# Nine of the first eighteen adjacency tiles issued from ScalarE's DMA queue

## The chip, the cores and the metric

The kernel runs on all eight cores of one Trainium2 chip. Each core runs the same program on its own rotation of the inputs. The metric is the device time in microseconds of the slowest core. Lower is better.

## The reference

```python
# N = 4096 nodes, 256 features, adj is 4096 x 4096 fp32
h = max(layernorm(x), 0)
h = (h @ W1.T + b1) @ W2.T + b2                 # 256 -> 128 -> 256
A = adj + eye;  r = A.sum(axis=1) ** -0.5
x = x + (r[:, None] * A * r[None, :]) @ h       # layer 0
h = max(layernorm(x), 0)
d = adj.sum(axis=1) ** -0.5
x = x + relu(((d[:, None] * adj * d[None, :]) @ h) @ W + b)   # layer 1
```

Nothing is small here but the weights: adj is 64 MiB, x is 4 MiB, all in fp32.

## The kernel before

The nodes are split into eight groups of 512. A tile `t r c` is the block of adj between row group r and column group c. It is 128 partitions by 4 by 512 fp32, one MiB, in 128 rows of 8 KiB. Group 7 (`OWN`) is the core's own share of the result. Every core computes all of layer 0 and the 512 rows of layer 1 that are its own. So every core reads all 64 tiles, and 13 of them twice, since the SBUF has 18 slots: 13 named `tiles` and 5 named `more_tiles`.

All work is written out in step lists, one for each engine: `PE_ORDER` (L49), `DVE_ORDER` (L61), `ACT_ORDER` (L77), `POOL_ORDER` and `LOAD_ORDER` (L94). An engine takes its steps strictly in the order of its list, and semaphores join the lists. The steps that matter here:

- `x g` (L358) loads the 512 KiB of features of group g, in 128 rows of 4 KiB. There are three buffers for x. So `x 3` waits until `sq 0` on ScalarE is done with buffer 0, `x 4` waits for `sq 1`, and so on (the wait is at L357). The wait stands in SyncE's own stream, and all loads behind it wait too.
- `weights` (L360, L361) loads W1 (128 rows of 1 KiB) and b1 (128 rows of 4 bytes).
- `t r c k` (L383) loads a tile into slot k. The first load of a slot waits for nothing. A later one waits until the readers of the slot's last content are done (L380, L382).
- `mean g` (L486, L487) on VectorE waits for x of group g. `relu0 g` (L641) on ScalarE waits for `mean g`, and `turn g` (L726) on TensorE waits for `relu0 g`. Then come `turned0 g` (L654) on ScalarE, `hidden g` (L772) on TensorE, `ucopy g` (L657) and `sq g` (L646) on ScalarE.
- `sum r c` (L495 for the first of a row group, L498 and L499 for the others) on VectorE adds tile (r, c) to the row sum of row group r, and waits for the tile. When all eight are added, `fold r` (L505) and `deg r` (L812, TensorE) give the degrees, and `scaleU r` (L553) gives the scaled operand U of group r.
- `row`, `erow` and `col` steps (all L735, 32 matmuls each) multiply a tile by U. The first of them, `col 0 0`, needs U of group 0, and that needs the whole of row group 0. All that TensorE does before it is `turn`, `hidden` and `deg 0`.

The beginning of the lists:

```
LOAD   x 0, weights, t 0 7, x 1, t 0 4, t 0 3, x 2, t 0 6, t 0 1, x 3, t 0 5, t 0 0, t 0 2, x 4, t 3 0, t 1 6,
       x 5, t 7 0, t 1 3, t 1 1, t 6 0, x 6, t 1 0, t 1 5, t 1 4, t 4 0, t 1 2 (second use of a slot), ...
DVE    sum 0 7, mean 0, mean 1, mean 2, sum 0 4, sum 0 1, sum 0 5, sum 0 0, mean 3, sum 0 3, mean 4, sum 0 2,
       mean 5, sum 0 6, fold 0, degA 0, d0 0, sum 1 1, mean 6, scaleU 0, ...
ACT    relu0 0, turned0 0, sq 0, relu0 1, ucopy 0, turned0 1, sq 1, ucopy 1, relu0 2, turned0 2, sq 2, relu0 3,
       ucopy 2, turned0 3, relu0 4, ucopy 3, turned0 4, sq 3, ...
PE     turn 0, hidden 0, ..., turn 4, hidden 4, deg 0, turn 5, hidden 5, col 0 0, erow 1 0, ...
```

(The slot number at the end of each `t` is left out in this extract.)

Of the kernel before, what the change touches and what calls it, by code (L numbers as in the profile page):

```python
# [24 lines left out]
SLOTS, MORE_SLOTS = 13, 5  # L25
# [81 lines left out]
def steps_of(text):  # L107
    return [tuple(int(w) if w.isdigit() else w for w in step.split()) for step in text.replace("\n", ",").split(",")
            if step.strip()]


def build_program():
    nc = bass.Bass("TRN2", target_bir_lowering=False, dynamic_dma_scratch_size=1024)
    adj = nc.dram_tensor("adj", [GROUPS, GROUPS, P, QB, GN], F32, kind="ExternalInput").ap()
# [11 lines left out]
    loads = steps_of(LOAD_ORDER)  # L126
# [24 lines left out]
    for n, load in enumerate(loads):  # L151
        if load[0] == "t":
            _, r, c, k = load
            loaded[k] += 1
            stays.setdefault((r, c), []).append((k, loaded[k]))
            fill[k, loaded[k]] = (r, c, len(stays[r, c]) == 1)
# [7 lines left out]
    def readers(r, c, first):  # L164

        only = len(stays[r, c]) == 1
        early = [step for step in (("ones", r, c), ("row", r, c), ("erow", r, c), ("sum", r, c)) if step in nth]
        late = [("col", r, c)] if ("col", r, c) in nth else []
        late += [("late", r)] if c == OWN else []
        late += [("own", c)] if r == OWN else []  # L170
        return (early if first else []) + (late if only or not first else [])
# [5 lines left out]
    with ExitStack() as ctx:  # L177
# [3 lines left out]
        def sem(name):  # L181
            return ctx.enter_context(nc.semaphore(name))
# [44 lines left out]
        slot_in = [sem(f"slot_in{k}") for k in range(SLOTS + MORE_SLOTS)]  # L227
# [65 lines left out]
        def slot(k):  # L293
            return tiles[k] if k < SLOTS else more_tiles[k - SLOTS]

        def early_x(g):
            return xs[:, g % X_RING]
# [47 lines left out]
        def wait_by_itself(engine, r, half):  # L345

            for step in by_itself[r][-1:]:
                engine.wait_ge(ecopy_ok if step[0] == "ecopy" else eadd_ok, 2 * nth[step] + half - 1)

        @block.sync  # L350
        def _(sp):
            fills = [0] * (SLOTS + MORE_SLOTS)
            for load in loads:
                kind = load[0]
                if kind == "x":
                    if load[1] >= X_RING:
                        sp.wait_ge(sq_ok, load[1] - X_RING + 1)  # L357
                    sp.dma_start(early_x(load[1]), x[load[1]]).then_inc(x_in[load[1]], 16)  # L358
                if kind == "weights":
                    sp.dma_start(W1s[:, :, :], W1t).then_inc(weights_in, 16)  # L360
                    sp.dma_start(b1s[:, :], b1).then_inc(weights_in, 16)  # L361
                if kind == "more":
                    sp.dma_start(W2s[:, :], W2t).then_inc(weights_late, 16)
                    sp.dma_start(Wl1s[:, :, :], Wl1).then_inc(weights_late, 16)
                    sp.dma_start(b2s[:, :], b2.to_broadcast([P, DF])).then_inc(weights_late, 16)
                    sp.dma_start(bl1s[:, :], bl1.to_broadcast([P, DF])).then_inc(weights_late, 16)
                if kind == "xa":
                    i = END_OF[load[1]]
                    if i < X_RING:
                        sp.wait_ge(sq_ok, max(q for q in range(GROUPS) if q % X_RING == i) + 1)  # L370
                    if i >= X_RING:
                        sp.wait_ge(h1_ok, i - X_RING + 1)
                    sp.dma_start(xs[:, i % X_RING], x[load[1]]).then_inc(x_again[i % X_RING], 16)
                if kind == "t":
                    _, r, c, k = load
                    fills[k] += 1
                    if fills[k] > 1:
                        for step in readers(*fill[k, fills[k] - 1]):
                            if step[0] in UNITS:
                                sp.wait_ge(unit_ps, unit_of[step] + 2)  # L380
                            else:
                                sp.wait_ge(sum_ok, nth[step])  # L382
                    sp.dma_start(slot(k)[:, :, :], adj[r, c]).then_inc(slot_in[k], 16)  # L383
            for b in range(QB):
                sp.wait_ge(res_ok, b + 1)
                sp.dma_start(out[b], hY[:, 1, b]).then_inc(out_st, 16)
            sp.wait_ge(out_st, 16 * QB)
# [236 lines left out]
        def _(act):  # L624
            def more_slots_used():

                act.wait_ge(unit_ps, more_units)
                act.wait_ge(sum_ok, more_sums)

            started = []  # L630
            for step in act_steps:
                kind, g = step[0], step[-1] if len(step) == 1 else step[1]
# [26 lines left out]
                if kind == "acc":  # L659
                    act.wait_ge(degree_ps, g + 1)  # L660
                    act.wait_ge(degA_ok, g + 1)
                    k = 2 * (g % 2)
                    nc.scalar.activation(acc[:, blocks(g)].rearrange("p (k b) n -> p k (b n)", k=2),
                                         ps[:, k:k + 2, 0:2 * UW], ACT.Copy).then_inc(acc_ok, 1)
                if kind == "ecopy":
                    r, c = step[1:]
# [245 lines left out]
```

## Time and profile before

| | |
|---|---|
| time, median of 3 runs | 389.61 us (389.5 to 390.01) |
| profiled execution, span of the slowest core (5) | 384.4 us |
| spans of the eight cores | 380.3 to 384.4 us |
| TensorE matmul busy | 345.5 us, 90% of the span |
| VectorE / ScalarE / GpSimd busy | 205.4 / 107.2 / 92.2 us |
| read from HBM by a core | 89.92 MB |
| DMA queue in use | one, SyncE's |

The profile gives the profiled execution no own time beside its span. The span counts from the first to the last instruction of the slowest core, and the median of the timed runs is 5.2 us above it. The page cuts the span into 40 slices of 9.6 us and gives for each the busy tenths of every engine and what the DMA engines moved. In the first six to seven slices TensorE is partly idle, and from the seventh on it is full to the end.

### The profile page before, as it was taken

How to read it: one execution, taken by the hardware profiler on the slowest of the kernel's cores; microseconds unless marked ns; L12 is line 12 of the kernel's file. 1: busy time of each engine (PE TensorE's matmuls, PEld its weight loads, DVE VectorE, ACT ScalarE, POOL GpSimd, SP SyncE). 2: the span in 40 equal slices, each digit the busy share in tenths (PEclk: the TensorE clock that was granted, in tenths of full speed). 3: DMA queues.
4: the chain of work that ended last, by engine and by line, in shares of the span. 5: the costliest groups of instructions: out<-in, count | busy, mean ns of one | idle time of the engine just before them, and what ended most of it. 6: DMA issues, size and time to landing. Idle time of an engine off the chain costs nothing.

```text
span 384.4 us, 7383 instructions; the slowest of 8 cores (380.3 to 384.4 us)
## 1 busy us (share of the span) xinstructions
PE 345.5 (90%) x2610; PEld 330.5 (86%) x2610; DVE 205.4 (53%) x385; ACT 107.2 (28%) x232; POOL 92.2 (24%) x98
## 2 busy tenths in 40 slices
PE   0176887999998999999999999999899999999994
PEld 0165777999998999999999999999799998988883
DVE  0456744694674486457463542202454687878624
ACT  0375643331530000000000000014004486785820
POOL 1031003102202200301203021000925564866410
PEclk9999999999998999999999999999999999999999
DMA  6999999999999999999999984336475051140001
GB/s 179 330 335 335 343 335 344 337 338 335 319 328 345 332 304 328 315 286 303 341 333 344 364 248 140 128 111 203 181 238 202 13 208 55 58 165 2 0 0 58
DMA packets 14869, 90.93 MB, mean 237 GB/s; under 512 B 1776, under 2 KB 2800, under 8 KB 4976
## 3 DMA queue, kind: packets, MB, share of 16 engines
q1 hardware_dynamic: 14832, 90.45, 70.0%
q8 instruction: 22, 0.36, 0.4%
q14 instruction: 15, 0.12, 0.1%
HBM read 89.92 MB, written 0.52 MB: 235 GB/s over the span
## 4 chain that ended last, share of the span: by engine, by line
PE 85%; DMA 5%; ACT 3%; DVE 3%; issue 3%; SPq 0%; DVEq 0%; ACTq 0%
PE ps L735 58%; PE ps L772 6%; PE ps L873 4%; PE ps L871 4%; PE ps L872 4%; PE ps L855 4%; PE ps L726 3%; DMA more_tiles<-adj 3%; DMA tiles<-adj 2%; PE ps L812 1%; ACT hY L641 1%; ACT turned L654 1%; PE ps L842 1%; DVE rsum L499 1%; DVE rsum L498 1%
## 5 line engine op out<-in xcount | busy, mean ns | idle before, releaser
L735 PE MATMUL ps<-U,tiles 128*128 128x129 f32 (+1 forms) x1696 | 198.2, 277 | 2.5 <-DVE acc L569 1.8
L735 PEld LDWEIGHTS ps<-U,tiles 128*128 128x128 f32 x1696 | 194.9, 193 | 3.3 <-issue 3.0
L679 ACT ACTIVATE hi<-tiles 128x1024 fp32r<-128x1024 f32 x16 | 16.6, 1051 | 153.2 <-PE ps L735 143.2
L569 DVE TENSOR_TENSOR acc<-acc,ps 128x258 f32<-128x258 f32 x56 | 23.2, 422 | 64.6 <-PE ps L735 64.5
L418 POOL TENSOR_TENSOR power<-degree,half_neg 128x4 f32<-128x4 f32 x8 | 8.1, 1008 | 152.6 <-DVE degree L519 152.6
L735 PE MATMUL ps<-U,more_tiles 128*128 128x129 f32 (+1 forms) x352 | 41.1, 275 | 0.0
L735 PEld LDWEIGHTS ps<-U,more_tiles 128*128 128x128 f32 x352 | 40.2, 191 | 0.2
L726 PE MATMUL ps<-ident,hY 128*128 128x128 f32 x64 | 13.7, 386 | 24.7 <-ACT hY L641 21.8
L726 PEld LDWEIGHTS ps<-ident,hY 128*128 128x128 f32 x64 | 11.2, 203 | 25.8 <-issue 25.8
L772 PE MATMUL ps<-W1s,turned 128*128 128x128 f32 x128 | 26.4, 391 | 5.3 <-ACT turned L654 5.3
L772 PEld LDWEIGHTS ps<-W1s,turned 128*128 128x128 f32 x128 | 24.7, 296 | 7.6 <-issue 7.6
L498 DVE TENSOR_TENSOR rsum<-rsum,tiles 128x1024 f32<-128x1024 f32 x19 | 23.2, 1222 | 6.5 <-DMA tiles<-adj 5.9
L871 PE MATMUL ps<-hi,Yparts 128*128 128x512 f32 x64 | 25.6, 400 | 0.0
L434 POOL TENSOR_TENSOR low<-tiles,hi 128x1024 fp32r<-128x1024 f32 x6 | 15.3, 2547 | 41.8 <-PE ps L735 37.1
L873 PE MATMUL ps<-low,Yparts 128*128 128x512 f32 x64 | 24.9, 390 | 0.0
L872 PE MATMUL ps<-hi,Yparts 128*128 128x512 f32 x64 | 24.9, 389 | 0.0
L499 DVE TENSOR_TENSOR rsum<-rsum,tiles 128x1024 f32<-128x1024 f32 x19 | 23.3, 1225 | 2.0
L447 POOL TENSOR_TENSOR xs<-xs,rsum 128x1024 f32<-128x1024 f32 x8 | 19.0, 2376 | 11.5 <-ACT rsum L689 11.5
L689 ACT ACTIVATE rsum<-b2s,ds 128x256 f32<-128x256 f32 x32 | 13.6, 496 | 28.7 <-POOL ds L441 28.7
L529 DVE TENSOR_TENSOR acc<-acc,ps 128x260 f32<-128x260 f32 x22 | 9.2, 424 | 17.2 <-PE ps L735 17.0
L591 DVE SCALAR_TENSOR_TENSOR xs<-ps,U,xs 128x256 f32<-128x256 f32 x32 | 13.7, 479 | 6.0 <-PE ps L855 5.5
L705 ACT ACTIVATE hY<-xs,ln_bias,ln_scale 128x256 f32<-128x256 f32 x32 | 16.5, 588 | 0.0
(70 smaller groups left out, 337.1 us busy)
## 6 DMA issues: line engine op xcount, KB each, us to landing
tiles<-adj SPq DMA_DIRECT2D x64, 1024.0 KB, 9.6
more_tiles<-adj SPq DMA_DIRECT2D x13, 1024.0 KB, 9.8
xs<-x SPq DMA_DIRECT2D x16, 512.0 KB, 7.5
out<-hY SPq DMA_DIRECT2D x4, 128.0 KB, 1.7
Wl1s<-Wl SPq DMA_DIRECT2D x1, 256.0 KB, 6.4
W1s<-W1t SPq DMA_DIRECT2D x1, 128.0 KB, 3.3
W2s<-W2t SPq DMA_DIRECT2D x1, 128.0 KB, 6.2
b2s<-b SPq DMA_DIRECT2D x1, 128.0 KB, 6.2
```

Of the source, the lines that this page charges most:

```text
L447: nc.gpsimd.tensor_tensor(xs[:, i % X_RING], xs[:, i % X_RING], bias2, ALU.add).then_inc(x_b2, 1)
L498: then(nc.vector.tensor_tensor(rsum[:, :, :], rsum[:, :, :], tile[:, 0:2], ALU.add))
L499: last = nc.vector.tensor_tensor(rsum[:, :, :], rsum[:, :, :], tile[:, 2:4], ALU.add)
L569: nc.vector.tensor_tensor(acc[:, at, 0:COL_ONE], acc[:, at, 0:COL_ONE], ps[:, 4 + half, 0:2 * UW].rearrange("p (b n) -> p b n", b=2)[:, :, ...
L679: nc.scalar.activation(hi[:, place], half_tile(stay[0], half)[0], ACT.Copy).then_inc(hi_ok, 1)
L705: last = nc.scalar.activation(hY[:, i % 2, b], xs[:, i % X_RING, b], ACT.Relu, bias=ln_bias[:, i % 2, b:b + 1], scale=ln_scale[:, i % 2, b ...
L726: last = nc.tensor.transpose(ps[:, bank, at:at + P], src[:, 2 * half + b, f * P:(f + 1) * P], ident[:, :])
L735: last = nc.tensor.matmul(ps[:, bank, b * UW + cols.start:b * UW + cols.stop], tile[:, j, at:at + P], operand(j), start=opens and b == 0 a ...
L772: last = nc.tensor.matmul(ps[:, BANK_H, b * HID:(b + 1) * HID], turned[:, b // 2, at:at + P], W1s[:, f], start=f == 0, stop=f == KF - 1)
L871: nc.tensor.matmul(ps[:, f, :], Yhi, high[:, j], start=first, stop=False)
L872: nc.tensor.matmul(ps[:, f, :], Ylo, high[:, j], start=False, stop=False)
L873: last = nc.tensor.matmul(ps[:, f, :], Yhi, low_half[:, j], start=False, stop=final)
```

## The change

```diff
+        by_act = [load for load in loads if load[0] == "t"][1:SLOTS + MORE_SLOTS:2]
+
         @block.sync
         def _(sp):
...
-                    sp.dma_start(slot(k)[:, :, :], adj[r, c]).then_inc(slot_in[k], 16)
+                    if load not in by_act:
+                        sp.dma_start(slot(k)[:, :, :], adj[r, c]).then_inc(slot_in[k], 16)
...
+            for _, r, c, k in by_act:
+                act.dma_start(slot(k)[:, :, :], adj[r, c]).then_inc(slot_in[k], 16)
             started = []
             for step in act_steps:
```

`by_act` holds (0,4), (0,6), (0,5), (0,2), (1,6), (1,3), (6,0), (1,5) and (4,0). All of them are first loads of their slots, so ScalarE issues them with no wait, ahead of its first step. SyncE keeps (0,7), (0,3), (0,1), (0,0), (3,0), (7,0), (1,1), (1,0) and (1,4), all loads of x and the weights, and every later tile. The step lists and all waits stay as they are, and so do the bytes moved.

## Rows read from the trace of the kernel before

**Rows 1.** The page's head and its line of busy time by engine.

```profile
span 384.4 us, 7383 instructions; the slowest of 8 cores (380.3 to 384.4 us)
...
PE 345.5 (90%) x2610; PEld 330.5 (86%) x2610; DVE 205.4 (53%) x385; ACT 107.2 (28%) x232; POOL 92.2 (24%) x98
```

**Rows 2.** The page's 40 slices of 9.6 us: TensorE, DMA engines, GB/s.

```profile
PE   0176887999998999999999999999899999999994
...
DMA  6999999999999999999999984336475051140001
GB/s 179 330 335 335 343 335 344 337 338 335 319 328 345 332 304 328 315 286 303 341 333 344 364 248 140 128 111 203 181 238 202 13 208 55 58 165 2 0 0 58
```

**Rows 3.** Busy time by stretch: length, engines, clock, DMA share, GB/s (last).

```profile
0.00:10.00 10.00, 0.00 (x0) 0.00 (x0) 0.00 (x0) 0.00 (x0) 1.10 (x11) 1.00 0.65 184
10.00:20.00 10.00, 1.94 (x8) 1.57 (x8) 3.85 (x5) 3.58 (x6) 0.00 (x0) 1.00 1.01 336
20.00:30.00 10.00, 7.35 (x32) 6.74 (x33) 6.29 (x6) 7.74 (x24) 3.25 (x2) 1.00 0.99 331
30.00:40.00 10.00, 6.21 (x28) 5.58 (x28) 6.47 (x7) 5.64 (x18) 1.20 (x2) 1.00 1.00 332
40.00:50.00 10.00, 7.28 (x32) 6.37 (x32) 7.23 (x8) 5.56 (x12) 0.00 (x0) 1.00 1.01 345
50.00:60.00 10.00, 8.01 (x36) 7.59 (x37) 3.64 (x8) 5.34 (x15) 1.01 (x1) 1.00 1.00 336
60.00:70.00 10.00, 9.16 (x53) 8.79 (x52) 3.88 (x6) 5.35 (x15) 3.41 (x5) 1.00 1.01 349
```

**Rows 4.** The same view of three single microseconds near the start.

```profile
4.00:5.00 1.00, 0.00 (x0) 0.00 (x0) 0.00 (x0) 0.00 (x0) 0.00 (x0) 1.00 0.48 96
5.00:6.00 1.00, 0.00 (x0) 0.00 (x0) 0.00 (x0) 0.00 (x0) 0.00 (x0) 1.00 0.68 83
6.00:7.00 1.00, 0.00 (x0) 0.00 (x0) 0.00 (x0) 0.00 (x0) 0.00 (x0) 1.00 0.59 156
```

**Rows 5.** Issue to landing of `b1` (L361, issued at 2.0).

```profile
DMA to landing us min/median/max: 6.7/6.7/6.7
```

**Rows 6.** Issue to landing of `x 0` (L358, issued at 1.1).

```profile
DMA to landing us min/median/max: 3.6/3.6/3.6
```

**Rows 7.** The chain that ended last, in order of time: start, us, what.

```profile
2.42 9.67 DMA more_tiles<-adj
...
65.72 8.16 PE ps L735 x64
...
105.81 7.79 DMA tiles<-adj
```

**Rows 8.** Timeline, VectorE: start, us, instruction, [idle before it <- what ended it].

```profile
12.20 1.23 DVE L495 TENSOR_TENSOR rsum<-more_tiles 128x1024 f32<-128x1024 f32 x1 [12.20 <-DMA more_tiles<-adj]
...
21.26 1.22 DVE L486 TENSOR_REDUCE xsum<-xs 128x4 f32<-128x1024 f32 x1 [5.00 <-DMA xs<-x]
...
27.34 1.23 DVE L498 TENSOR_TENSOR rsum<-rsum,more_tiles 128x1024 f32<-128x1024 f32 x1 [2.02 <-DMA more_tiles<-adj]
...
35.76 1.22 DVE L498 TENSOR_TENSOR rsum<-rsum,tiles 128x1024 f32<-128x1024 f32 x1 [1.09 <-DMA tiles<-adj]
...
38.23 1.21 DVE L486 TENSOR_REDUCE xsum<-xs 128x4 f32<-128x1024 f32 x1
```

**Rows 9.** Timeline, ScalarE: `relu0 0` and `relu0 3`.

```profile
16.20 1.70 ACT L641 ACTIVATE hY<-xs,mean 128x256 f32<-128x256 f32 x4
...
39.87 1.71 ACT L641 ACTIVATE hY<-xs,mean 128x256 f32<-128x256 f32 x4 [0.22 <-DVE mean L487]
```

**Rows 10.** Timeline, SyncE's queue: the issues of `x 3` and `x 6`.

```profile
22.73 0.33 SPq L358 DMA_DIRECT2D xs<-x  x1
...
54.68 0.33 SPq L358 DMA_DIRECT2D xs<-x  x1
```

**Rows 11.** Waits of TensorE from 65 us on: total, times, longest.

```profile
PE ps L735 <- DVE acc L569: 1.8, 1, 1.8
PE ps L812 <- DVE folded L505: 1.4, 1, 1.4
```

## The prediction

> **What bounds the kernel now.** I read the page first. TensorE is busy 90% of the span [rows 1], but not evenly: the slices show 0, 1, 7, 6, 8, 8, 7 tenths and then 9 nearly to the end [rows 2]. So there are two stages. From about 65.5 us on TensorE is the bound; its list has a fixed length, and after 65 us its waits are only a few us [rows 11]. Before that, TensorE waits for a chain. The chain of waits names it: the landing of tile (0,7) at 12.1 (2.42 + 9.67), then VectorE, ScalarE and TensorE in turn, until the first tile product, `col 0 0`, at 65.72 [rows 7]. Thus the question is one only: when does `col 0 0` start after the change?
>
> Second, the stretches of 10 us. The DMA engines are full from 10 us on, at 331 to 349 GB/s [rows 3]. Adding the rows gives the bytes moved by a time, in MB: 1.84 by 10 us, 5.20 by 20, 8.51 by 30, 11.83 by 40, 15.28 by 50, 18.64 by 60, 22.13 by 70. In these units a tile is 1.049, an x load 0.524 and W1 0.131.
>
> Third, VectorE's timeline, for when data landed [rows 8]. Its list makes it wait for a certain order of landings. (0,7) comes at 12.20, `x 2` at 21.26, (0,1) at 27.34, (0,0) at 35.76. In SyncE's list the bytes up to the end of each are 1.70, 4.85, 6.95 and 9.57 MB; the sums above reach them at 9.6, 19.0, 25.3 and 33.2 us. A load is thus seen 2.0 to 2.6 us after its bytes are through, I take 2.3, and the single queue serves loads in order.
>
> **The change: issues.** Nine issues leave SyncE's stream and nine enter ScalarE's. One such issue takes 0.3 to 0.4 us (0.33 for `x 3`, [rows 10]), so nine take 3 to 4 us of ScalarE. It has nothing to do before 14.9 us, as `relu0 0` starts at 16.20 behind the wait for `mean 0` and a table load [rows 9]. Cost nothing; were that cover gone, 4 us. SyncE saves about as much, but its queue was never empty after 10 us [rows 3], so this is worth nothing either. No wait is added.
>
> **The change: who is served first.** This is where the time lies. Before, (0,7) stood behind x 0, W1 and b1 only. Now 9.44 MB are issued on a second queue in the first microseconds and compete with all that SyncE issues, and SyncE's queue holds every x and the tile that VectorE's list takes first. The trace of before has one queue and cannot show how the engines share between two. The ends are: SyncE's loads lose nothing, or they lose all until ScalarE's nine are through. Between them are a split by bytes, and a split by turns, in which a row of one queue follows a row of the other whatever its size. I take turns, for this reason: in one queue, the small rows cost far more than their bytes. From 4 to 7 us, where b1's 128 rows of 4 bytes and W1's rows of 1 KiB pass, only 0.34 MB move in 3 us (96, 83 and 156 GB/s, [rows 4]), and b1 with 0.5 KB needs 6.7 us to land [rows 5]. The step of a queue looks to be the row, not the byte. Every load here has 128 rows, so each SyncE load, small or large, lets one ScalarE tile pass.
>
> The Trainium skill, "DMA: Bandwidth & Descriptors", Queues, rings and completion order, says the same of the mechanism: each DMA engine goes round the queues that have work, a packet at a time. By that rule the sum is the one below; no row here shows it.
>
> One gain stands against it. In that hole from 4 to 7 us the engines could have moved 1.0 MB at 335 GB/s instead of 0.34, and ScalarE's tiles can fill it. That is 2.0 us earlier for all later bytes. So a landing is now the time at which the old curve reaches its bytes, minus 2.0, plus 2.3.
>
> Turns are x 0, W1, b1, (0,7), x 1, (0,3), x 2, (0,1), x 3, then (0,0), which comes after all nine of ScalarE:
> - (0,7), fourth turn: 0.52 + 0.13 + 1.05 + 4 tiles (4.19) = 5.90 MB, reached at 22.1, lands at 22.4. Before 12.1: 10.3 later. `mean 0` and `relu0 0` follow directly, so `sq 0` and the issue of `x 3` go from 22.73 to 33.0.
> - x 2, seventh turn: 11.14 MB, 37.9, lands at 38.2.
> - (0,1), eighth: 13.24 MB, 44.1, lands at 44.4.
> - x 3, ninth, issued in time at 33.0: 14.81 MB, lands at 48.9.
> - (0,0): 15.86 MB, 51.7, lands at 52.0. Before 35.76: 16.2 later.
>
> VectorE's list has `mean 3` right behind `sum 0 0` (38.23, [rows 8]) and `relu0 3` behind that (39.87, waits for the mean, [rows 9]). So `relu0 3` goes to 56.1. The other path to it, from `relu0 0` over ScalarE and TensorE, is 39.87 - 16.20 = 23.7 long and would be ready at 26.5 + 23.7 = 50.2, so it does not decide. From `relu0 3` to `col 0 0` before there is a dense chain of ScalarE and TensorE (65.72 - 39.87 = 25.9 us) that the change leaves alone. Its data are there: x 5 is through at 17.95 MB and lands at 58.2, while VectorE after 52.0 has eight passes of 1.2 us [rows 8] ahead of `mean 5`, to 62; x 6 is issued 14.8 us after `relu0 3` (54.68 - 39.87, [rows 9, 10]), at 70.9, into a queue that has run dry (20.05 MB were issued by then, through at 62), and lands some 3.6 us later as x 0 did [rows 6], at 74.5; only `mean 6` (1.4 us) and `scaleU 0` stand between it and `col 0 0`, so by 79 is early enough. So `col 0 0` starts 16.2 us later, at 81.9.
>
> What comes back: at that point the tiles are further ahead of TensorE than before, as all 18 slots are filled. The stretch of 7.79 us on the chain that waits for a tile [rows 7] and the 1.4 us of TensorE behind `fold 2` [rows 11] should go, nothing else in TensorE's full stage. I take 1.5 (between 0 and the 3.2 of both rows together). Sum: 16.2 - 1.5 = 14.7 later, a span of 399.1 us; with the same 5.2 us around the span, 389.6 + 14.7 = 404.3 us. I say 404.
>
> **The rivals.** (a) A split by bytes. (0,0) has 6.42 MB of SyncE's ahead of and with it, so 12.85 in all, at 43.0, lands at 43.3: 7.6 late. (0,7) has 3.41, lands at 15.0, 2.9 late. Minus 1.5: 6.1, thus 395.7 us. For it: one engine's rate is a rate of bytes once rows are large. Against: the 4-byte rows above.
>
> (b) SyncE's queue is kept whole: ScalarE's tiles only take what it leaves, in the hole from 4 to 7 us and while SyncE waits for `sq`. Then (0,7) comes at 12 or before, all behind it up to 2.0 us earlier, and `col 0 0` with it: 387.6 us, faster. It decides if (0,7) lands by 12.1. For it: the hole is there. Against: nothing in the program puts SyncE's rows first.
>
> (c) No change, 389.6: the two effects cancel, or both queues are drained in nearly the order of the old list. For it: all bytes and TensorE's list are the same, and (0,2) and (0,5) of the same row group come earlier. Against: (0,0), which VectorE's list waits for, was the seventh tile and becomes the thirteenth. In a sentence apart: the Trainium skill, "DMA: Bandwidth & Descriptors", Rules for kernel authors, holds that issuing from several engines gives no bandwidth and saves only issue time, since they interleave on the same engines. By that rule alone the time would be the same, and the full DMA share in rows 3 agrees that there is no bandwidth to gain.
>
> (d) ScalarE's queue goes first. (0,7) then has 9.44 + 1.70 = 11.14 MB, lands at 38.2, 26.1 late, and now the path from `relu0 0` decides: 26.1 - 1.5 = 24.6, thus 414.2 us.
>
> **How the numbers follow.** Turns 0.55, (a) 0.25, (b) 0.09, (c) 0.07, (d) 0.04. A difference within 0.2% can't be told from none. Slower 0.55 + 0.25 + 0.04 = 0.84, same 0.07, faster 0.09. The turns case by itself runs from 399 to 408: the seen delay 2.0 to 2.6, the hole 0 to 2 us, the catching up 0 to 3.2. (a) reaches from 392 to 399. The range 392 to 408 leaves out (b), (c) and (d), 0.20 in all.
>
> **What would show it.** `sum 0 7` (L495) at about 22 instead of 12.20; the first wait of VectorE grows, and later waits at L486 and L498 too. `relu0 3` near 56. The DMA share drops to near nothing from about 62 to 72 us, where it was full, and near full from 4 to 7 us, where it was half. The first L735 near 82, and the slices of TensorE the same from there on, shifted by nearly two. If (0,7) lands at 15 and L735 begins at 73, it is the split by bytes. If (0,7) lands by 12, the prediction is wrong at its root. If L735 begins at 82 and yet the time is below 400, the catching up was mis-sized.

## The result, and the profile after

The changed kernel takes 405.25 us (median of 4 runs, 404.81 to 406.21), the kernel before 389.81 us in the same comparison: a ratio of 1.039, with a 95% interval of 1.0364 to 1.0416. It is 15.4 us slower. 404 was forecast.

The page of the changed kernel first: the head, busy time by engine, the 40 slices (now 10.1 us each), the DMA queues (packets, MB, share of the engines' time) and one of the issues (the last number is the time from issue to landing).

```profile
span 404.5 us, 7383 instructions; the slowest of 8 cores (398.7 to 404.5 us)
...
PE 341.7 (84%) x2610; PEld 327.7 (81%) x2610; DVE 205.2 (51%) x385; ACT 106.6 (26%) x232; POOL 92.0 (23%) x98
...
PE   0006616699999799999999999999989999999995
...
DMA  7999994469999998999999998422749041340001
...
q1 hardware_dynamic: 13536, 81.01, 60.0%
q10 hardware_dynamic: 1296, 9.44, 7.2%
...
b1s<-b SPq DMA_DIRECT2D x1, 0.5 KB, 17.3
```

Compare with [rows 1, 2]. TensorE's busy time has hardly changed (345.5 to 341.7 us), but its full stage starts in the ninth slice, where it was the eighth and the slices were shorter. There is a second queue, q10, with the 9.44 MB of ScalarE. The DMA engines drop to 4, 4 and 6 tenths in the seventh to ninth slice, where they were full. `b1`, half a KB, lands 17.3 us after its issue; it was 6.7 [rows 5].

The timeline of the changed kernel at the places of [rows 8 to 10] (start, us, instruction, idle before it and what ended that):

```profile
25.58 1.23 DVE L498 TENSOR_TENSOR rsum<-more_tiles 128x1024 f32<-128x1024 f32 x1 [25.58 <-DMA more_tiles<-adj]
29.59 1.70 ACT L646 ACTIVATE hY<-xs,mean 128x256 f32<-128x256 f32 x4
36.11 0.33 SPq L360 DMA_DIRECT2D xs<-x  x1
41.09 1.22 DVE L489 TENSOR_REDUCE xsum<-xs 128x4 f32<-128x1024 f32 x1 [9.83 <-DMA xs<-x]
47.36 1.22 DVE L501 TENSOR_TENSOR rsum<-rsum,more_tiles 128x1024 f32<-128x1024 f32 x1 [2.22 <-DMA more_tiles<-adj]
55.92 1.23 DVE L501 TENSOR_TENSOR rsum<-rsum,tiles 128x1024 f32<-128x1024 f32 x1 [3.35 <-DMA tiles<-adj]
60.03 1.71 ACT L646 ACTIVATE hY<-xs,mean 128x256 f32<-128x256 f32 x4 [9.41 <-DVE mean L490]
73.70 0.33 SPq L360 DMA_DIRECT2D xs<-x  x1
83.44 8.45 PE L740 MATMUL ps<-U,tiles 128*128 128x129 f32 x64
```

Line by line these are (0,7), `relu0 0`, the issue of `x 3`, `x 2`, (0,1), (0,0), `relu0 3`, the issue of `x 6`, and `col 0 0`. `relu0 3` had waited 9.41 us for the mean behind (0,0).

The landings show why. Here are those of the first 48 us on that core, from the completion events of the trace. ScalarE's are on the left of each pair:

| ScalarE | lands | SyncE | lands |
|---|---|---|---|
| (0,4) | 11.2 | x 0 | 9.9 |
| (0,6) | 14.6 | W1 | 14.1 |
| (0,5) | 19.8 | b1 | 19.2 |
| (0,2) | 26.0 | (0,7) | 25.5 |
| (1,6) | 30.3 | x 1 | 29.7 |
| (1,3) | 37.0 | (0,3) | 36.4 |
| (6,0) | 41.8 | x 2 | 41.0 |
| (1,5) | 47.7 | (0,1) | 47.2 |

They go in pairs within 0.5 to 1.3 us, and W1 and b1 have a full tile as partner just as (0,7) has. That is the split by turns. The view of the DMA queues, cut to the stretch from 20 to 45 us, counts it (packets, MB, share; a packet is a row of a load, besides 137 of under 512 bytes among both):

```profile
q10 hardware_dynamic: 647, 4.74, 55.1%
q1 hardware_dynamic: 645, 3.64, 44.1%
```

The two queues passed the same number of rows, and not the same number of bytes.

Two stretches of the same work, by the view of stretches. First the kernel before, from `col 0 0` to `deg 2`, and from there to the end; then the changed kernel. The columns are as in [rows 3].

```profile
65.50:118.30 52.80, 51.43 (x450) 51.16 (x448) 36.07 (x45) 18.35 (x53) 8.29 (x11) 1.00 0.99 331
118.30:384.40 266.10, 258.58 (x2012) 247.16 (x2011) 138.34 (x304) 59.78 (x105) 76.58 (x70) 0.99 0.59 199
```

```profile
83.40:138.40 55.00, 52.24 (x450) 51.97 (x449) 36.07 (x45) 18.35 (x53) 7.54 (x10) 0.97 0.92 296
138.40:404.50 266.10, 259.26 (x2011) 248.02 (x2011) 138.34 (x304) 59.78 (x105) 76.56 (x70) 0.99 0.58 197
...
0.00:10.00 10.00, 0.00 (x0) 0.00 (x0) 0.00 (x0) 0.00 (x0) 1.10 (x11) 1.00 0.72 181
10.00:20.00 10.00, 0.00 (x0) 0.00 (x0) 0.00 (x0) 0.00 (x0) 0.00 (x0) 1.00 0.90 289
...
60.00:70.00 10.00, 5.75 (x25) 5.22 (x26) 9.47 (x10) 5.57 (x12) 0.00 (x0) 0.56 0.55 204
70.00:80.00 10.00, 6.54 (x41) 6.07 (x40) 3.25 (x8) 6.31 (x17) 1.01 (x1) 0.78 0.38 119
```

The last 266.1 us are equal. Of the 20.1 us by which the span grew, 17.9 lie ahead of `col 0 0` and 2.2 between it and `deg 2`. Nothing was caught up. In the mean of the eight cores `col 0 0` starts 19.0 us later, and the spans grow by the same 19.0 us (382.6 to 401.6).

### The profile page after: what moved, and what is told of

Same layout as the page of the kernel before. It is cut to its first block, busy times and chain, and to the rows that moved or that the text cites. A ratio compares the mean times of both kernels' runs of the same rounds, so it can differ in the third digit from the quotient of the medians.

```text
span 404.5 us, 7383 instructions; the slowest of 8 cores (398.7 to 404.5 us)
## 1 busy us (share of the span) xinstructions
PE 341.7 (84%) x2610; PEld 327.7 (81%) x2610; DVE 205.2 (51%) x385; ACT 106.6 (26%) x232; POOL 92.0 (23%) x98
## 3 DMA queue, kind: packets, MB, share of 16 engines
q10 hardware_dynamic: 1296, 9.44, 7.2%
## 4 chain that ended last, share of the span: by engine, by line
PE 77%; DMA 13%; DVE 3%; ACT 3%; issue 3%; SPq 0%; DVEq 0%; ACTq 0%
PE ps L740 55%; DMA tiles<-adj 7%; DMA more_tiles<-adj 6%; PE ps L876 4%; PE ps L877 4%; PE ps L878 4%; PE ps L860 3%; PE ps L777 3%; PE ps L817 2%; PE ps L731 1%; ACT hY L646 1%; DVE rsum L501 1%; PE ps L847 1%; ACT turned L659 1%; DVE rsum L502 1%
## 5 line engine op out<-in xcount | busy, mean ns | idle before, releaser
L572 DVE TENSOR_TENSOR acc<-acc,ps 128x258 f32<-128x258 f32 x56 | 23.2, 422 | 64.9 <-PE ps L740 64.7
L731 PE MATMUL ps<-ident,hY 128*128 128x128 f32 x64 | 10.2, 312 | 48.0 <-ACT hY L646 35.8
L731 PEld LDWEIGHTS ps<-ident,hY 128*128 128x128 f32 x64 | 8.4, 161 | 48.9 <-issue 48.9
L777 PE MATMUL ps<-W1s,turned 128*128 128x128 f32 x128 | 25.2, 379 | 5.2 <-ACT turned L659 5.2
L777 PEld LDWEIGHTS ps<-W1s,turned 128*128 128x128 f32 x128 | 23.7, 285 | 6.8 <-issue 6.8
L501 DVE TENSOR_TENSOR rsum<-rsum,tiles 128x1024 f32<-128x1024 f32 x19 | 23.2, 1222 | 8.6 <-DMA tiles<-adj 7.8
L437 POOL TENSOR_TENSOR low<-tiles,hi 128x1024 fp32r<-128x1024 f32 x6 | 15.3, 2546 | 41.8 <-PE ps L740 37.1
L532 DVE TENSOR_TENSOR acc<-acc,ps 128x260 f32<-128x260 f32 x22 | 9.1, 423 | 17.3 <-PE ps L740 17.1
L710 ACT ACTIVATE hY<-xs,ln_bias,ln_scale 128x256 f32<-128x256 f32 x32 | 16.5, 586 | 0.0
```

What stands on the lines that cost most here:

```text
L501: then(nc.vector.tensor_tensor(rsum[:, :, :], rsum[:, :, :], tile[:, 0:2], ALU.add))
L572: nc.vector.tensor_tensor(acc[:, at, 0:COL_ONE], acc[:, at, 0:COL_ONE], ps[:, 4 + half, 0:2 * UW].rearrange("p (b n) -> p b n", b=2)[:, :, ...
L710: last = nc.scalar.activation(hY[:, i % 2, b], xs[:, i % X_RING, b], ACT.Relu, bias=ln_bias[:, i % 2, b:b + 1], scale=ln_scale[:, i % 2, b ...
L731: last = nc.tensor.transpose(ps[:, bank, at:at + P], src[:, 2 * half + b, f * P:(f + 1) * P], ident[:, :])
L777: last = nc.tensor.matmul(ps[:, BANK_H, b * HID:(b + 1) * HID], turned[:, b // 2, at:at + P], W1s[:, f], start=f == 0, stop=f == KF - 1)
```

## The experiments

Times are given against the kernel before as it was measured beside them. Its median was 386.9 us for the first four kernels, 387.65 for the next four and 390.26 for the last four, so it is the difference that counts. "First product" is the start of `col 0 0`, mean of the eight cores: 64.1 us in the kernel before, 83.1 in the changed one. The landings named below without a core are such means too. Before / changed: (0,7) 11.4 / 23.5, x 3 28.1 / 50.7, (0,0) 34.5 / 54.7, x 6 61.4 / 77.2.

**What is a turn?** Two kernels cut each of ScalarE's tiles in two transfers. (Their waits for these tiles count both, which is left out here.)

```diff
-                act.dma_start(slot(k)[:, :, :], adj[r, c]).then_inc(slot_in[k], 16)
+                for j in (0, 2):
+                    act.dma_start(slot(k)[:, j:j + 2, :], adj[r, c][:, j:j + 2, :]).then_inc(slot_in[k], 16)
```

> ScalarE issues each of its nine tiles as two transfers of 128 rows of 4 KiB. If the two queues take turns, whether the turn is a row or a transfer, a SyncE load now lets only half a tile pass: (0,7) has 1.70 + 2.10 = 3.80 MB with it instead of 5.90 and lands near 19 instead of 25.5; (0,0) has 6.42 + 5.24 = 11.66 MB, lands near 43 instead of 55.8; the first tile product comes 12 to 13 us earlier and the time is 392 to 394 us. If the engines split by bytes, nothing changes: (0,7) at 25.5, 405 us.

Measured: 408.01 us, +21.1, ratio 1.0552 (1.051 to 1.0593), first product 85.1. (0,7) lands at 16.5: turns again, not bytes, which would have left it at 23.5. It is also earlier than the 19 of the expectation: three half tiles landed ahead of it and not four, as (0,6)'s second half came at 20.1. From 10 to 35 us ScalarE's queue passed 900 packets and SyncE's 784, so here the turns are only roughly one for one. But (0,0) lands at 56.9 and not at 43, since `x 3`, which stands ahead of it, was issued late. The chain of this kernel (start, us, what) and its timeline:

```profile
9.82 3.21 ACTq L637
...
13.06 3.65 ACTq L637
...
16.74 5.70 ACTq L637
...
3.80 33.25 ACTq L637 DMA_DIRECT2D tiles<-adj  x14
...
37.13 1.28 ACT L649 ACT_TABLE_LOAD   x1 [37.13 <-issue]
44.96 0.33 SPq L362 DMA_DIRECT2D xs<-x  x1
```

From the twelfth issue on, single issues take up to 5.70 us; the first three took 0.4. ScalarE is stuck in its own queue until 37 us, so `relu0 0` and `sq 0` are late. The issues, which the prediction had at nothing, are covered for nine transfers, but not for eighteen of 128 rows each.

```diff
+                for p in (0, P // 2):
+                    act.dma_start(slot(k)[p:p + P // 2, :, :], adj[r, c][p:p + P // 2, :, :]).then_inc(slot_in[k], 16)
```

> ScalarE issues each of its nine tiles as two transfers of 64 rows of 8 KiB. If the turn is a row, nothing changes against the changed kernel: (0,7) lands near 25.5, 405 us. If the turn is a whole transfer, each SyncE load lets half a tile pass: (0,7) near 19, 392 to 394 us.

Measured: 418.55 us, +31.7, ratio 1.0835 (1.0762 to 1.0908), first product 96.0. (0,7) lands at 23.5, as in the changed kernel, but that alone doesn't decide: four halves landed ahead of it and a fifth with it, where the changed kernel has three tiles ahead and a fourth with it. The engines also moved less (see below), and the two happen to cancel. The test is what follows. On the slowest core, behind (0,7), two halves land between each two of SyncE's loads: x 1 at 30.0 after both halves of (0,5), (0,3) at 38.7 after both of (0,2), x 2 at 45.2 after both of (1,6), at 45.0. The count of packets from 25 to 45 us (as above) says the same:

```profile
q10 hardware_dynamic: 385, 2.51, 57.0%
q1 hardware_dynamic: 388, 2.02, 45.3%
```

So turns go by rows and not by transfers. Whether one row or a few go in a turn isn't shown. The eighteen issues, of 64 rows each, were all done by 15 us here, so what stalled ScalarE in the kernel above is not the number of transfers. The time was missed for another reason, the rate. In the stretches (columns as in [rows 3]), this kernel and then the changed one:

```profile
20.00:40.00 20.00, 7.88 (x42) 7.07 (x43) 3.91 (x5) 10.71 (x27) 1.22 (x2) 1.00 1.02 221
40.00:60.00 20.00, 6.60 (x33) 5.77 (x31) 8.74 (x8) 6.17 (x19) 1.20 (x2) 0.58 1.03 230
```

```profile
20.00:40.00 20.00, 6.74 (x32) 5.92 (x32) 3.92 (x5) 8.65 (x21) 1.22 (x2) 1.00 1.00 332
40.00:60.00 20.00, 7.76 (x41) 7.11 (x40) 12.60 (x13) 7.94 (x25) 2.98 (x2) 0.71 0.99 334
```

Full DMA engines, but a third less moved while transfers of 64 partitions are among the work.

**Which tiles, and how many.**

```diff
-        by_act = [load for load in loads if load[0] == "t"][1:SLOTS + MORE_SLOTS:2]
+        by_act = [load for load in loads if load[0] == "t"][9:SLOTS + MORE_SLOTS]
```

> ScalarE issues the last nine of the first eighteen tiles, none of row group 0, and SyncE the first nine. Turns: (0,7) lands near 25.5 as in the changed kernel, but (0,0) now has 9.57 + 9.44 = 19.0 MB with it and lands near 65 instead of 55.8, so the first tile product comes 9 us later still: 414 us. If what costs is that tiles of row group 0 sit on the wrong queue, this is near 390 us.

Measured: 413.33 us, +26.4, ratio 1.0689 (1.0648 to 1.073), first product 91.1. (0,7) at 23.2, (0,0) at 62.0. The tiles that nobody needs early are the worst ones to give to the other queue, as the turns have it; that row group 0 sits on the wrong queue is not what costs.

```diff
+        by_act = [load for load in loads if load[0] == "t"][1:8:2]
```

> ScalarE issues only (0,4), (0,6), (0,5) and (0,2). Turns: four turns pass before (0,7), so it lands near 25.5 unchanged, but (0,0) has only 10.6 MB with it and lands near 43; then the path from relu0 0 (29.6) over ScalarE and TensorE, 23.7 us long, decides relu0 3: 53.3 instead of 60.0, so 398 to 399 us. If the landing of (0,0) alone decided, 393 us; if the loss is proportional to the tiles moved, 4/9 of 15.4 us, 396.7 us.

Measured: 397.65 us, +10.8, ratio 1.0291 (1.0251 to 1.0332), first product 73.5. (0,7) at 23.2, unchanged, and (0,0) at 39.7, even earlier than the 43 I expected. Still 9.4 us are lost at the first product: on the profiled core `relu0 0` starts at 28.89 and `relu0 3` at 50.03, with no wait for a mean, so here the path from `relu0 0` decides. It took 21.1 us and not 23.7, hence 50 and not 53.3. The absolute time, 397.65, lies next to the proportional rival (396.7 us), but that was reckoned from another base; its 6.8 us are well below the 10.8 measured.

**When the nine are issued.**

```diff
+            act.wait_ge(x_in[1], 16)
             for _, r, c, k in by_act:
```

> ScalarE waits until x 1 has landed (13.8 us before the change) and then issues its nine tiles. (0,7) is as early as before, 12 us. relu0 0 waits for the nine issues (some 7 us) and starts near 22 instead of 16.2 (before) or 29.6 (changed). Turns from there on put some six of the nine tiles ahead of (0,0): 12.7 MB, landing near 45 instead of 35.6, relu0 3 near 49 instead of 39.9. So 6 to 9 us slower than before and 6 to 9 us faster than the changed kernel. If the delay of (0,7) and of ScalarE's first step were all that matters, as a rival has it, 6 us slower than before with relu0 3 at 46; if the loss comes from the head of the queues alone (b1 and W1 among the turns), no slower than before but for ScalarE's issues.

Measured: 393.4 us, +5.8, ratio 1.0171 (1.0139 to 1.0202), first product 71.1. On the profiled core (the columns as in [rows 9]):

```profile
21.81 1.70 ACT L647 ACTIVATE hY<-xs,mean 128x256 f32<-128x256 f32 x4
...
49.17 1.71 ACT L647 ACTIVATE hY<-xs,mean 128x256 f32<-128x256 f32 x4 [6.23 <-DVE mean L490]
```

Both are where the expectation put them, 22 and 49. `relu0 3` waits 6.23 us for the mean behind (0,0), so the turns behind the head of the queue cost by themselves. The time alone would not have told it from the rival of 6 us; the 49.17 does.

**How much is the order of VectorE's list.**

```diff
-sum 0 7, mean 0, mean 1, mean 2, sum 0 4, sum 0 1, sum 0 5, sum 0 0, mean 3, sum 0 3, mean 4, sum 0 2, mean 5
-sum 0 6, fold 0, degA 0,
+mean 0, sum 0 4, sum 0 6, sum 0 5, sum 0 7, sum 0 2, mean 1, sum 0 3, mean 2, sum 0 1, mean 3, sum 0 0, mean 4
+mean 5, fold 0, degA 0,
```

(The rest of the line stays, here and in the next one.)

> The changed kernel with the head of VectorE's list in the order in which its data land: mean 0, sum 0 4, 0 6, 0 5, 0 7, 0 2, mean 1, sum 0 3, mean 2, sum 0 1, mean 3, sum 0 0, mean 4, mean 5, fold 0. Landings stay (x 0 at 10, (0,7) at 25.5, x 2 at 41, x 3 at 50, (0,0) at 56), as the queues do. relu0 0 starts near 13 instead of 29.6, relu0 3 near 53.5 instead of 60, relu0 4 near 60 instead of 65, so the first tile product 5 us earlier and the time 5 us below the changed kernel, still 10 above before: two thirds of the loss are in the landings themselves, one third in a list that fits the old order. If the list's order were all of the loss, the time is near that of before; if none, it is that of the changed kernel.

Measured: 397.79 us, +10.1, ratio 1.0264 (1.0244 to 1.0284), first product 76.2. `relu0 3` at 52.91 and `relu0 4` at 59.88. Against the changed kernel that is 6.9 us earlier at the first product (83.1 to 76.2), and some 5 us by the ratios (1.039 and 1.0264). So 5 to 7 us of the loss were a list made for other landings, and the larger part are the landings.

The same on the kernel before, as a control and as a candidate (it replaces the same two lines):

```diff
...
+mean 0, sum 0 7, mean 1, sum 0 4, sum 0 3, mean 2, sum 0 6, sum 0 1, mean 3, sum 0 5, sum 0 0, sum 0 2, mean 4
+fold 0, mean 5, degA 0,
-d0 0, sum 1 1, mean 6, scaleU 0,
+d0 0, sum 1 1, scaleU 0, mean 6,
```

> The kernel before, one queue, with the head of VectorE's list in the order of its landings (mean 0, sum 0 7, mean 1, sum 0 4, 0 3, mean 2, sum 0 6, 0 1, mean 3, sum 0 5, 0 0, 0 2, mean 4, fold 0, mean 5) and mean 6 behind scaleU 0. relu0 0 starts near 7.5 instead of 16.2 and relu0 3 near 30 instead of 39.9, but x 4 lands at 39.8 as before, so relu0 4 starts near 42.3 instead of 45.1, and the first tile product 2.8 us earlier: 2 to 3 us faster than before. If (0,1), (0,5) and (0,0) in the list were the whole limit, as much as 9 us faster; if the data for TensorE's first products are the limit, no change.

Measured: 387.91 us, +0.3, ratio 1.0001 (0.9984 to 1.0019), no change, though the first product comes at 60.8, 3.3 us earlier. (Not by `relu0 4`, which starts at 45.07 on the profiled core as before, and not at 42.3.) On the profiled core the chain has

```profile
52.53 15.71 DMA tiles<-adj
...
68.59 5.47 PE ps L735 x32
```

Tile (1,0), the second product's, lands at 68.2, and TensorE waits 2.02 us for it. But this is so on that core alone. The seven others have no such wait of a microsecond or more, but one of 1.7 to 3.5 us between 87 and 92 us, ahead of the product with (2,0), and it is there that the gain is lost. That tile was issued 3.0 us earlier than in the kernel before (74.1 to 77.1 in the mean) and landed 1.1 us later (89.3 to 88.2): it waits in a full queue, for the rate of the loads. That was the third of the expectations, and mine was wrong. The two fitted kernels, measured side by side, are 9.9 us apart, and 15.4 us at the first product.

**The head of the queue.** b1 moved behind x 3, in the kernel before and then in the changed one (with a semaphore of its own; the waits for it, left out here, follow):

```diff
+                    if load[1] == 3:
+                        sp.dma_start(b1s[:, :], b1).then_inc(b1_in, 16)
                 if kind == "weights":
-                    sp.dma_start(b1s[:, :], b1).then_inc(weights_in, 16)
```

> The kernel before with the load of b1 (128 rows of 4 bytes) moved from the head of SyncE's list to behind x 3. If b1 makes the hole of 4 to 7 us, the hole closes, (0,7) lands near 10 instead of 12.1, (0,0) near 33.6 instead of 35.6, all of ScalarE's chain 2 us earlier and the time 2 us below before. If the hole is the start of the queue itself, nothing moves.

Measured: 387.49 us, -0.2, ratio 0.9999 (0.9983 to 1.0015). (0,7) at 10.4 instead of 11.4, but (0,0) at 34.4 instead of 34.5. On the slowest core the engines move 0.75 MB from 4 to 7 us without b1, where it was 0.34. The hole costs one microsecond at the head. It is gone again by (0,1), 26.8 against 26.7, which is ahead of b1's new place; why isn't shown.

> The changed kernel with the load of b1 (512 bytes in 128 rows) moved from the head of SyncE's list to behind x 3. Turns: b1 no longer lets a tile pass ahead of (0,7), which stands in the third turn in place of the fourth: it lands near 18 instead of 23.2 (mean of the cores), 5 us earlier for 512 bytes. (0,0) comes after all nine of ScalarE's tiles either way and moves 0 to 2 us, and it decides relu0 3, so the time is 0 to 2 us below the changed kernel, 13 to 16 above before. A split by bytes moves (0,7) by nothing but the hole, 2 us at most.

Measured: 405.86 us, +15.6, ratio 1.0402 (1.0375 to 1.0429), first product 83.1. (0,7) lands at 20.2 instead of 23.5 and x 2 at 36.0 instead of 39.7; (0,0) at 55.3 instead of 54.7. In the table of landings one turn is gone. 512 bytes had held up what stood behind them, down to x 3, by some 3 us, less than the 5 I gave them, more than the hole's 2; and the time doesn't move, since (0,0) stands behind all nine tiles in any case.

**The other way round: the small loads on ScalarE's queue.**

```diff
+            for g in range(X_RING):
+                act.dma_start(early_x(g), x[g]).then_inc(x_in[g], 16)
...                                  # behind sq g:
+                    if g + X_RING < GROUPS:
+                        act.wait_ge(sq_ok, g + 1)
+                        act.dma_start(early_x(g), x[g + X_RING]).then_inc(x_in[g + X_RING], 16)
```

(SyncE's own first loads of x are taken out.)

> The kernel before with the eight first loads of x on ScalarE's queue, each issued right behind the sq that frees its buffer, and all tiles and weights on SyncE's. Turns: a short queue gets ahead, so x lands some 4 to 5 us after its issue whatever SyncE has queued: x 4 near 35 instead of 39.2 (mean of the cores), x 5 near 45 instead of 47.1, x 6 near 59 instead of 61.4. The tiles keep their bytes and come as before. VectorE's waits for x 5 and x 6 go, but the chain through (0,0) and relu0 3 stays: the time within 1 us of before. If the queues were served in the order of issue, the landings of x would stay.

Measured: 391.78 us, +1.5, ratio 1.004 (1.0019 to 1.0062), a small loss, with the first product at 67.0, 2.9 us later. x 1 and x 2, issued at the start, come early (9.8 and 14.9 instead of 13.0 and 20.8), and (0,7) pays with 3.0 us. But x 4 lands at 42.2 and x 6 at 64.6, later than before, not earlier. On the profiled core x 3 was issued at 25.94 and landed at 35.8, 9.9 us later; the page has a median of 10.1 us:

```profile
xs<-x ACTq DMA_DIRECT2D x8, 512.0 KB, 10.1
```

x 3 did get ahead of the nine tiles that SyncE had issued behind (0,0), so it is not the order of issue. The expectation of 4 to 5 us was wrong, in part by a term that it left out: x 3 and the tile that passes with it are 1.57 MB, 4.7 us at 335 GB/s, and a landing is seen some 2.3 us after its bytes are through, so turns from the moment of issue give about 7 us (an estimate). Some 3 us are left over. The same 10 us stand in `held_back`, where (0,4) was issued near 14 and landed at 24.6. What is already taken in from the full queue may be served first; that is a guess, not shown.

**Can the pieces give a better kernel?**

```diff
-x 4, t 3 0 9, t 1 6 8, x 5, t 7 0 7, t 1 3 6, t 1 1 5, t 6 0 4, x 6, t 1 0 3, t 1 5 2, t 1 4 1, t 4 0 0
+x 4, t 3 0 9, t 1 6 8, x 5, t 7 0 7, t 1 0 3, t 6 0 4, x 6, t 4 0 0, t 1 3 6, t 1 1 5, t 1 5 2, t 1 4 1
```

(VectorE's list is that of `before_fitted`, with the sums of row group 1 in the new order.)

> before_fitted with the tiles that TensorE takes first, (1,0), (6,0), (4,0), loaded ahead of (1,3), (1,1), (1,5), (1,4), and row group 1 summed in the new order; one queue. If the landing of (1,0) was what took back the 3.3 us of before_fitted, it now lands near 55 and the first product near 61 is followed by the second without a wait; fold 1 and fold 2 then wait for the last tiles of row groups 1 and 2, so 1 to 3 us faster than before in all. If the whole of the rest is bound by the rate of the loads, no change.

Measured: 389.37 us, -0.9, ratio 0.998 (0.9964 to 0.9996), at the edge of what can be told. The first product comes at 61.0 and the second follows at once, but then the timeline of TensorE has

```profile
86.38 0.95 PE L812 MATMUL ps<-pick_one,folded 128*128 128x2 f32 x8
91.27 3.91 PE L735 MATMUL ps<-U,tiles 128*128 128x130 f32 x20 [3.94 <-DMA tiles<-adj]
```

The wait is for (2,0), which lands at 90.9 on this core, and is as long as what was won; the other cores wait 2.0 to 3.6 us at the same place. It is the wait that seven of the eight cores had in `before_fitted`, so the landing of (1,0), which the expectation aimed at, was the wrong one. (2,0) goes into a slot that TensorE's product with (3,0) frees, but that isn't the limit: in the mean it was issued 3.2 us earlier than in the kernel before (73.8 to 77.1) and landed 1.8 us later (90.0 to 88.2). The rate of the loads is.

> refit with the first loads of x on ScalarE's queue as in x_on_act. x 4 lands near 30 instead of 39.2, so relu0 4 starts near 36 instead of 45, and the first product comes when row group 0 is folded (near 42) and hidden 5 is done: near 57, 7 us before the kernel before. Then the tiles of row groups 1 and 2 at 335 GB/s are late for fold 1 and fold 2, and give most of it back: 2 to 4 us faster than before. If the rate of the loads bounds it all, no change.

Measured: 389.81 us, -0.5, ratio 0.9997 (0.9979 to 1.0016), first product 62.7 where 57 was expected. x 4 lands at 34.2, not at 30, for the same 10 us from issue (median 10.1 on its page too), and x 6 at 62.2. No version here beats the kernel before by more than 0.2%.

## Why the prediction was right, and where it wasn't

The mechanism, turns by rows, and the deciding place, (0,0), were right. That 404 came so near to 405.25 is in part luck. The shift was forecast as 14.7 us. In the two traces it is 20.1 by the slowest core and 19.0 in the mean, so the terms were 4.3 to 5.4 us short, and the base that they were added to lay 3.6 us above the trace that they were read from (see "The time around the span").

- **One queue's loads wait for the other's, row against row.** Forecast, and shown: by the pairs of landings and the 647 and 645 packets, by `half_rows` (smaller rows on ScalarE's queue, (0,7) 7 us earlier), by `half_parts` (smaller transfers of equal rows, still 385 against 388 packets), and from the other side by `late_tiles`. The rule of the Trainium skill, "DMA: Bandwidth & Descriptors", Queues, rings and completion order, agrees in kind (a round over the queues by packets); here a load of 128 rows let 128 rows pass, whether its own rows had 8 KiB or 4 bytes.
- **(0,7).** Forecast 22.4, 10.3 us later. Measured 25.5 on the profiled core and 23.5 in the mean, 12.1 later than the 11.4 of before. The step that failed is the gain: "ScalarE's tiles can fill it. That is 2.0 us earlier". From 4 to 7 us the engines did move more, 0.70 MB against 0.34, but by 10 us they had moved 1.81 MB against 1.84 before, and from 10 to 20 us 2.89 against 3.36. The hole had been put down to small rows. The view of the DMA queues shows that this holds for its first microsecond alone, where 210 of 212 packets are under 2 KB. The first line below is the kernel before from 5 to 7 us, the second the changed kernel from 6 to 7:

```profile
DMA packets 49, 0.24 MB, mean 119 GB/s; under 512 B 19, under 2 KB 20, under 8 KB 20
```

```profile
DMA packets 21, 0.12 MB, mean 123 GB/s; under 512 B 0, under 2 KB 0, under 8 KB 12
```

There the bytes are in large rows that go slowly; why isn't shown. So one of the two readings from which turns were chosen was in good part wrong, and that turns came out right owes something to luck. The turn of b1 ((0,6) to (0,5)) took 5.2 us on this core and 4.3 in the mean, that of W1 3.4 and 3.9; their bytes with their tile would take 3.1 and 3.5 us at 335 GB/s (an estimate).
- **(0,0) and `relu0 3`.** Forecast 52.0 and 56.1, measured 55.8 and 60.03. Some 3 of these 4 us are those of (0,7), carried on. That (0,0) decides and not the path from `relu0 0` is shown by `after_b1_later` ((0,7) 3.3 earlier, same time), by `held_back` ((0,7) as before, still 5.8 lost), and by `four_tiles` as the opposite case.
- **From `relu0 3` to `col 0 0`.** Forecast as a dense chain "that the change leaves alone", 25.9 us. It took 23.4 (60.03 to 83.44). Two `turn` steps on TensorE took 1.07 and 1.06 us in it, where each took 1.94 in the kernel before. Why is open. It hid more than 2 us of the delay ahead of it.
- **x 6 and the dry queue.** Forecast: issued at 70.9, the DMA engines near idle from 62 to 72. Measured 73.70, with shares of 0.55 and 0.38 from 60 to 80 us. Right in kind.
- **`col 0 0`.** Forecast 16.2 us later; 17.9 on the profiled cores, 19.0 in the mean (64.1 to 83.1).
- **"What comes back: 1.5".** Nothing came back. In the mean the spans grew by the same 19.0 us as the first product was late. The wait for tile (2,5) did not go. In the chain of the profiled core it is 9.18 us instead of 7.79 [rows 7]; in the mean of the cores the time from issue to landing stayed, 7.9 instead of 8.1:

```profile
121.19 1.23 DVE rsum L501
122.51 1.24 DVE rsum L502
123.82 9.18 DMA tiles<-adj
...
133.16 1.24 DVE rsum L501
...
136.84 1.72 PE ps L817 x8
```

That tile goes into the slot of (2,7) (slot 4 in the load list), and SyncE waits for VectorE's `sum 2 7` ahead of the issue: the two rows above the transfer. VectorE's list holds that sum behind adds that wait for TensorE's products. So the load is tied to TensorE's progress and moves with it; a store of earlier tiles can't help. The eight small matmuls of `deg 2` behind the wait also took 1.72 us on this core instead of 1.02, at a granted clock of 0.55 instead of 1.00. These two terms are the 2.2 us that it lost here.
- **The time around the span.** The sum carried 5.2 us over as if they were a cost around the span. They are not. In every run whose spans are on record, of the kernel before and of all others, the time is 1.5 to 2.2 us above the span of the slowest core; in the profiled run of the changed kernel it is 406.21 against 404.5. By that the profiled execution of the kernel before, with its 384.4, took about 386.0 us (an estimate), 3.6 below the median of 389.6 that the forecast started from. So the 5.2 us are 1.6 around the span and 3.6 by which executions of one kernel differ: the four medians of the kernel before are 386.9, 387.65, 389.81 and 390.26. This is also why the time grew by 15.4 us only. The trace of the kernel before stands at the level of the two lower medians, and beside those the shift of the first product and that of the time agree within 2 us: 27.0 and 26.4 (`late_tiles`), 31.9 and 31.7 (`half_parts`), 21.0 and 21.1 (`half_rows`), 12.1 and 10.1 (`after_fitted`), 9.4 and 10.8 (`four_tiles`), 7.0 and 5.8 (`held_back`). Beside the two higher ones the time falls short, in the changed kernel (19.0 and 15.4) and in `after_b1_later` (19.0 and 15.6). What makes the kernel before 3 us slower there isn't shown.
- **The issues at nothing.** Right for nine (1.06 to 7.74 us, done before any work), no longer for eighteen of 128 rows.
- **Rival (c)**, no change, rested in part on the rule of the Trainium skill, "DMA: Bandwidth & Descriptors", Rules for kernel authors, that issuing from several engines doesn't help bandwidth. That half holds, 332 GB/s from 20 to 40 us, where it was 331 and 332. But interleaving is not neutral: it put (0,0) 20 us later.

## What to carry to other kernels

When DMA is the full resource of a stage, the order of loads is its schedule, and a second queue shuffles that order row against row: every small load of the first queue, even one of 512 bytes, lets a large one pass. Before moving loads to another queue, find by the rows which loads will pass the one that the chain waits for, and add up their bytes; the issue time saved counts for little. A span and a median of other executions are not to be joined in one sum: their difference here was mostly the spread between executions. And read whether a later wait is for the rate of the loads or for a slot that the slow engine frees: the second kind moves along with it and gives nothing back. Look on every core before naming the tile: the profiled one alone waited for another.

## What the runs showed of the hardware that was not expected

- Tiles in two transfers of 64 partitions lowered the rate of all traffic to 221 and 230 GB/s at a DMA share of 1.02 and 1.03, against 332 and 334 for whole tiles. The Trainium skill, "DMA: Bandwidth & Descriptors", Rules for kernel authors, advises one transfer over all 128 partitions since halves serialize; here they did worse than that.
- A queue takes in only so much: with transfers of 4 KiB rows, ScalarE's twelfth to fourteenth issue took 3.21, 3.65 and 5.70 us, and 14 of them 33.25 us. Eighteen transfers of 64 rows of 8 KiB were all issued by 15 us.
- A load put on a second, empty queue beside a full one landed some 10 us after its issue, in `x_on_act`, `refit_x_on_act` and (10.8 us, a whole tile) `held_back`.
- The granted clock of TensorE differs between cores that do the same work. In the changed kernel, on the profiled core, it was 0.67, 0.56 and 0.78 in the stretches of 10 us from 50 to 80 us, between the levels of 1.2 and 2.4 GHz. In the kernel before, the profiled core stayed at 1.00 [rows 3], but four of the eight cores had 0.65 to 0.69 from 30 to 60 us. So the low clock ahead of `col 0 0` doesn't come with the change alone. What it cost can be read at one place, `deg 2`: 0.7 us, at 0.55 after TensorE had waited 2.76 us.
